# First pass: sixteen of 128 quarter blocks turned by VectorE in 32x32 blocks instead of by TensorE

## The diff under test

Eight half supers (I = 3, 5 in slab 0; 1, 3, 5 in slabs 1 and 2; none in slab 3), each of the two quarters u = 0 and 1, are no longer transposed by PE. The same 512x512 block is loaded a second time into a free ring slot, in a layout in which partition 32a+c holds the rows 32r+c (r = 0 to 15) of the 128 columns of group a, in runs of 128 floats. DVE turns each quarter with one instruction (`turn`), 32x32 blocks, into `stage`. The rows of a turned block then lie on the partitions in another order, so `q_product` takes its weights from copies of `h_hi`/`h_lo` in that order (through HBM), four stores take the place of one, and the column sums are gathered separately. ACT makes the `hi` of both turned quarters from `stage`, with the column sums; the copy from PSUM falls away for them, and so does DVE's `hi` of quarter u = 0. On DVE the first turn of a half super stands at the end of iteration u = 3 of the super before, the second in iteration u = 0, behind the natural `lo`.

```diff
+    QUADS = {0: (3, 5), 1: (1, 3, 5), 2: (1, 3, 5), 3: ()}
+    QUART = P // 4
...
+        def is_quad(J, q):
+            return q // 4 in QUADS[J] and q % 4 < 2
...
+        def on_act(J, q):
+            return is_quad(J, q) or hi_on_act(q, J == SL - 1)
...
+                if is_quad(J, 4 * I + 2 * h):
+                    sp.wait_ge(t_turned, turned_before(J, 4 * I + 2))
+                    for a in range(4):
+                        rows_a = slice(a * QUART, (a + 1) * QUART)
+                        sp.dma_start(adjT[I // 2, J * TS + a].rearrange("(b c) w -> c b w", c=QUART)[:, :, (I % 2) * BANK:(I % 2 + 1) * BANK],
+                                     stage[rows_a, 0:2, :, :].rearrange("p u b c -> p (u b) c")).then_inc(stored[h], 16)
+                    return
...
+            def load_quad(J, I):
+                if turned_before(J, 4 * I):
+                    sp.wait_ge(t_turned, turned_before(J, 4 * I))
+                src = adj[I * BANK:(I + 1) * BANK, :].rearrange("(r c) k -> c r k", c=QUART)
+                for a in range(4):
+                    first = J * WIDE + a * P
+                    sp.dma_start(quad[a * QUART:(a + 1) * QUART, :, :], src[:, :, first:first + P]).then_inc(quad_in, 16)
...
+                    if is_quad(J, q):
+                        act.wait_ge(t_turned, turned_before(J, q + 1))
+                        act.wait_ge(t_used, g - 1)
+                        for b in range(2):
+                            ins = act.activation(hi[:, 2 + q % 2, b * BANK:(b + 1) * BANK], t_dst(q)[:, b, :], ACT.Copy,
+                                                 accum_out=csq_part[:, J, 2 * u + b, QUADS[J].index(q // 4):QUADS[J].index(q // 4) + 1])
+                        ins.then_inc(t_hi_act, 1)
+                        if first and q % 4 == 1 and q // 4 <= NG - 2:
+                            n = q // 4 + 1
+                            split_h(n, pt[:, n % 2 * BANK:(n % 2 + 1) * BANK], LN0 + n, ACT.Relu)
+                        continue
...
+            def turn(J, q):
+                g = J * SLOTS + q
+                if q % 4 == 0:
+                    dve.wait_ge(quad_in, 64 * (turned_before(J, q) // 2 + 1))
+                    dve.wait_ge(stored[0], stored_before(0, J, q // 4))
+                dve.wait_ge(t_lo, g - 3)
+                b0 = 2 * (q % 4) * QUART
+                dve.transpose(t_dst(q).rearrange("p b (r c) -> p b r c", c=QUART),
+                              quad[:, :, b0:b0 + 2 * QUART].rearrange("p r (b c) -> p b r c", c=QUART)).then_inc(t_turned, 1)
...
+                    if u == 0 and is_quad(J, q + 1):
+                        turn(J, q + 1)
+                    by_act = on_act(J, q)
                     if not by_act:
-                        dve.wait_ge(t_out, 2 * g + 2)
+                        dve.wait_ge(t_out, 2 * evacs_before(J, q + 1))
...
                     dve.tensor_tensor(lo_t, t_dst(q), f32(hi_t), ALU.subtract).then_inc(t_lo, 1)
+                    if u == 3 and q + 1 < SLOTS and is_quad(J, q + 1):
+                        turn(J, q + 1)
...
+                    if is_quad(J, q):
+                        wh, wl = hq_hi[:, J % 2, j * P:(j + 1) * P]
...
-                        if q > 0:
+                        if q > 0 and not is_quad(J, q):
                             transposes(J, q)
```

More of the change, by code:

```diff
@@ L53, in gnn_stack_kernel @@
     adjT_v = adjT.rearrange("s t p c -> p s t c")
+    h_scratch = nc.dram_tensor("h_scratch", [SL - 1, 2, BANK, P], F32, kind="Internal").ap()
     ctx = ExitStack()
@@ L76, in gnn_stack_kernel @@
         keep = nc.alloc_sbuf_tensor_at("keep", [P, KEEP, N], F32, offset=KEEP_AT)
+        hq_hi = nc.alloc_sbuf_tensor_at("hq_hi", [P, 2, BANK], F32R, offset=KEEP_AT)
+        hq_lo = nc.alloc_sbuf_tensor_at("hq_lo", [P, 2, BANK], F32R, offset=KEEP_AT + 2 * BANK * 4)
+        csq_part = sb("csq_part", [P, SL - 1, 4, 3])
+        csq = sb("csq", [P, SL - 1, 4])
+        csn = sb("csn", [P, SL - 1, 4])
         acc = sb("acc", [P, N])
@@ L131, in gnn_stack_kernel @@
         t_lo = sem("t_lo")
+        quad_in = sem("quad_in")
+        t_turned = sem("t_turned")
+        hq_stored = sem("hq_stored")
+        hq_in = sem("hq_in")
+        cs_zero = sem("cs_zero")
+        csq_sum = sem("csq_sum")
+        csq_moved = sem("csq_moved")
+        cs_red = sem("cs_red")
         t_used = sem("t_used")
@@ L242, in hi_on_act, with turned_before, evacs_before, act_his @@
             return q % 4 != 0 if last else q % 2 == 1
-        ACT_HI = SLOTS // 2
+        def is_quad(J, q):
+            return q // 4 in QUADS[J] and q % 4 < 2
+        QUARTERS = [(J, q) for J in range(SL) for q in range(SLOTS)]
+        def turned_before(J, q):
+            return sum(is_quad(*it) for it in QUARTERS[:J * SLOTS + q])
+        def evacs_before(J, q):
+            return J * SLOTS + q - turned_before(J, q)
+        def on_act(J, q):
+            return is_quad(J, q) or hi_on_act(q, J == SL - 1)
+        def act_his(J, q):
+            return sum(on_act(*it) for it in QUARTERS[:J * SLOTS + q + 1])
+        def dve_his(J, q):
+            return J * SLOTS + q + 1 - act_his(J, q)
+        def stored_before(h, J, I):
+            return 16 * (J * SUP + I) + (48 * (turned_before(J, 4 * I) // 2) if h == 0 else 0)
+        quad = raw[:, RING0, :, :].rearrange("p u w -> p (u w)").rearrange("p (r c) -> p r c", c=P)
         LN0, LN1, LN2, LN3 = 0, NG, 2 * NG, 3 * NG
@@ L379, in store_half @@
             def store_half(J, I, h):
-                sp.wait_ge(t_out, (J * SLOTS + 4 * I + 2 * h + 2) * 2)
+                if is_quad(J, 4 * I + 2 * h):
[5 more added lines that the diff above has]
+                    return
+                sp.wait_ge(t_out, evacs_before(J, 4 * I + 2 * h + 2) * 2)
                 src = stage[:, 2 * h:2 * h + 2, :, :].rearrange("p u b c -> p (u b) c")
@@ L384, in store_half, with store_h, load_h @@
                              src).then_inc(stored[h], 16)
+            def load_quad(J, I):
[5 more added lines that the diff above has]
+                    sp.dma_start(quad[a * QUART:(a + 1) * QUART, :, :], src[:, :, first:first + P]).then_inc(quad_in, 16)
+            def store_h(J):
+                sp.wait_ge(hs_lo, 2 * J + 1)
+                gs = slice(2 * J * BANK, (2 * J + 1) * BANK)
+                for i, src in enumerate((h_hi, h_lo)):
+                    sp.dma_start(h_scratch[J, i].rearrange("(t p) d -> p t d", p=P),
+                                 f32(src[:, gs]).rearrange("p (t d) -> p t d", d=P)).then_inc(hq_stored, 16)
+            def load_h(J):
+                sp.wait_ge(hq_stored, 32 * (J + 1))
+                if J >= 2:
+                    sp.wait_ge(t_used, (J - 1) * SLOTS)
+                for i, dst in enumerate((hq_hi, hq_lo)):
+                    for a in range(4):
+                        sp.dma_start(f32(dst[a * QUART:(a + 1) * QUART, J % 2, :]).rearrange("p (b d) -> p b d", d=P),
+                                     h_scratch[J, i, a * P:(a + 1) * P, :].rearrange("(b c) d -> c b d", c=QUART)).then_inc(hq_in, 16)
             def load_pair(oc, kk):
@@ L396, in slab @@
                         load_super(J + 1, 0, guard=True)
+                    if I + 1 in QUADS[J]:
+                        load_quad(J, I + 1)
+                    if (J, I) in ((0, 1), (0, 4), (1, 1)):
+                        store_h(I // 3 if J == 0 else 2)
+                    if (J, I) in ((0, 2), (0, 5), (1, 2)):
+                        load_h(I // 3 if J == 0 else 2)
+                    if last and I == 1:
+                        sp.wait_ge(t_used, (SL - 1) * SLOTS)
                     if last and 1 <= I <= SL:
@@ L401, in slab @@
                     if last and I == SUP - 2:
+                        sp.wait_ge(t_turned, turned_before(SL - 1, SLOTS - 1))
                         load_pair(0, 0)
@@ L452, in _ @@
             for h in range(2):
-                sp.wait_ge(stored[h], 16 * SL * SUP)
+                sp.wait_ge(stored[h], stored_before(h, SL - 1, SUP))
             def load_visit_pair(m):
@@ L483, in _ @@
             pool.memset(ident[:, :], 0.0).then_inc(ident_zero, 1)
+            pool.memset(cs_part[:, :, :], 0.0).then_inc(cs_zero, 1)
             pool.wait_ge(ident_zero, 1)
@@ L521, in _, with move_sums @@
                 norm_factors(g % 2, LN0 + g)
+            def move_sums(J):
+                pool.wait_ge(csq_sum, J + 1)
+                for a in range(4):
+                    for b in range(4):
+                        ins = pool.tensor_copy(csn[b * QUART:(b + 1) * QUART, J, a:a + 1], csq[a * QUART:(a + 1) * QUART, J, b:b + 1])
+                ins.then_inc(csq_moved, 1)
             for J in range(1, SL):
+                move_sums(J - 1)
                 slab(J - 1)
@@ L606, in slab @@
                         natural_hi(J, q + 1, first)
+                    if is_quad(J, q):
[9 more added lines that the diff above has]
+                        continue
                     if not (first and q < 4):
```

(54 more changed lines are left out.)

## The program it belongs to

```python
h = relu(layernorm(x));  x = x + (adj / rowsum(adj)) @ h @ W_in + (adj.T / colsum(adj)[:, None]) @ h @ W_out
h = relu(layernorm(x));  x = x + (adj.T @ h) / colsum(adj)[:, None]
h = relu(layernorm(x));  x = x + concat([h, adj @ h], 1) @ W_l2
h = relu(layernorm(x));  n1 = silu((adj @ h) @ W3 + b3);  x = x + silu((adj @ n1) @ W3 + b3)
```

## Where the time went without the edit

| | |
|---|---|
| median of 3 runs | 1251.53 us (1251.39 to 1255.62) |
| profiled execution | 1250.52 us, span 1248.7 us |
| PE busy | 1231.1 us (99%) |
| DVE busy | 978.7 us (78%) |
| ACT busy | 891.4 us (71%) |
| DMA moved | 362.17 MB, mean 290 GB/s |
| PE transposes of the first pass (L1205) | 133.6 us, 1024 instructions |
| chain that ended last, share by engine | PE 87%, DVE 6%, ACT 3% |

### Its profile

How to read it: one execution, slowest core, us unless ns; L and a number is a source line. 1 busy time by engine, 2 the same in 40 slices (tenths; PEclk the granted TensorE clock), 3 DMA queues, 4 the chain that set the end, 5 groups by cost and what they waited for, 6 DMA issues and landing times.

```text
span 1248.7 us, 16403 instructions
## 1 busy us (share of the span) xinstructions
PE 1231.1 (99%) x6124; PEld 1026.7 (82%) x6124; DVE 978.7 (78%) x1262; ACT 891.4 (71%) x1474; POOL 131.7 (11%) x164
## 2 busy tenths in 40 slices
PE   8999999999999999999999999999999999999998
PEld 7888888888888887778888888888887888888886
DVE  7998777787777888998989989565647954549887
ACT  5777777777777887888888787565537844458774
POOL 2000000000000322202222222020101000000000
PEclk9999999999999999999999999999999999999999
DMA  9777777878887988899889999675657975768794
GB/s 308 286 292 286 284 275 270 294 267 285 298 300 280 333 290 304 315 359 346 319 327 347 342 350 352 244 286 204 244 192 245 358 254 214 265 247 303 292 385 165
DMA packets 116687, 362.17 MB, mean 290 GB/s; under 512 B 5760, under 2 KB 12672, under 8 KB 116608
## 3 DMA queue, kind: packets, MB, share of 16 engines
q1 hardware_dynamic: 112384, 359.03, 79.0%
q10 hardware_dynamic: 4224, 2.10, 0.6%
HBM read 291.90 MB, written 69.21 MB: 289 GB/s over the span
## 4 chain that ended last, share of the span: by engine, by line
PE 87%; DVE 6%; ACT 3%; POOL 1%; issue 1%; DMA 1%; SPq 0%; ACTq 0%; DVEq 0%; POOLq 0%
PE psP L1156 22%; PE psT L1156 11%; PE psP L1158 11%; PE psT L1205 8%; PE psQ L1156 7%; PE psT L1158 5%; PE psQ L1130 5%; PE psQ L1132 4%; PE psQ L1131 4%; PE psQ L1158 3%; PE psE L1167 3%; DVE lo L1071 1%; DVE lo L919 1%; DVE lo L1042 1%; ACT hi L621 1%
## 5 line engine op out<-in xcount | busy, mean ns | idle before, releaser
L1071 DVE TENSOR_TENSOR lo<-raw,hi 128x1024 fp32r<-128x1024 f32 x231 | 278.3, 1231 | 102.3 <-ACT hi L725 101.8
L725 ACT ACTIVATE hi<-raw 128x1024 fp32r<-128x1024 f32 x231 | 241.0, 1057 | 125.6 <-PE psP L1158 69.4
L919 DVE TENSOR_TENSOR lo<-stage,hi 128x1024 fp32r<-128x1024 f32 x128 | 156.2, 1221 | 69.0 <-ACT hi L621 68.1
L1156 PE MATMUL psP<-hi,h_hi 128*128 128x512 f32 x496 | 166.2, 416 | 4.2 <-DVE lo L850 4.0
L850 DVE TENSOR_TENSOR lo<-raw,hi 128x1024 fp32r<-128x1024 f32 x128 | 155.8, 1217 | 3.7 <-ACT hi L586 3.7
L613 ACT ACTIVATE stage<-psT 128x512 f32<-128x512 f32 x256 | 148.9, 587 | 10.4 <-PE psT L1205 10.1
L1156 PE MATMUL psP<-lo,h_hi 128*128 128x512 f32 x496 | 154.5, 393 | 0.0
L1158 PE MATMUL psP<-hi,h_lo 128*128 128x512 f32 x496 | 153.5, 391 | 0.0
L621 ACT ACTIVATE hi<-stage 128x1024 fp32r<-128x1024 f32 x72 | 76.2, 1058 | 99.6 <-PE psQ L1132 99.3
L586 ACT ACTIVATE hi<-raw 128x1024 fp32r<-128x1024 f32 x128 | 134.3, 1049 | 6.5 <-DMA raw<-in_adj_dram 3.6
L1042 DVE TENSOR_TENSOR lo<-raw,hi 128x1024 fp32r<-128x1024 f32 x104 | 124.9, 1232 | 11.6 <-ACT hi L693 11.1
(11 more groups left out here) (203 smaller groups left out, 2024.8 us busy)
## 6 DMA issues: line engine op xcount, KB each, us to landing
raw<-adjT_scratch SPq DMA_DIRECT2D x144, 1024.0 KB, 5.0
raw<-in_adj_dram SPq DMA_DIRECT2D x122, 1024.0 KB, 7.4
adjT_scratch<-stage SPq DMA_DIRECT2D x64, 1024.0 KB, 5.2
keep<-in_adj_dram SPq DMA_DIRECT2D x4, 1024.0 KB, 11.8
keep<-adjT_scratch SPq DMA_DIRECT2D x3, 1024.0 KB, 4.9
raw<-in_adj_dram SPq DMA_DIRECT2D x4, 512.0 KB, 6.5
out_dram<-x ACTq DMA_DIRECT2D x8, 256.0 KB, 4.3
acc<-adjT_scratch SPq DMA_DIRECT2D x1, 1024.0 KB, 6.9
```

The lines of the kernel that those rows point to most:

```text
L725: act.activation(hi_at(place2(n)), tile2(n), ACT.Copy).then_inc(a_hi, 1)
L919: dve.tensor_tensor(lo_t, t_dst(q), f32(hi_t), ALU.subtract).then_inc(t_lo, 1)
L1071: dve.tensor_tensor(lo_at(place2(n)), tile2(n), f32(hi_at(place2(n))), ALU.subtract).then_inc(a_lo, 1)
L1156: pe.matmul(dst[:, b, :], wh, m[:, half[b]], start=opens, stop=False)
```

## Expected

PE sets the first pass's pace, but DVE was expected to cancel its 16.5 us saving; terms of 8 x 0.8, 2 x 1.3 and 2 x 1 gave 11 us, or 8. Forecast 1260 us, 1250 to 1270 in 8 cases of 10.

## On the chip

Change in run time: +2.0%.

With the change the kernel takes 1279.05 us (1277.86 to 1283.34, 4 runs) against 1251.46 us before, measured beside it: a ratio of 1.0202, 95% interval 1.018 to 1.0223. It is 27.6 us slower. The profiled execution spans 1277.3 us, 28.6 us more than before.

A forecast was written before the change was run, and what follows sets the result against it.

The forecast's parts named there:

- the sum of the forecast: First pass: 8 x 0.8 + 2 x 1.3 + 2 x 1 = 11 us slower at 1.2 us a turn, 8 at a somewhat shorter turn.
- The loads fall in supers where the queues have room: First pass, DMA queues: the extra 8 MB of loads fit, as DMA is 0.77 busy; no time was added for them.
- PE saves nothing, because the turn stands between the two `lo`s: Start of turned half supers: DVE's first turn delays the natural `lo`; none of PE's 16.5 us remains, PE starts 0.6 us later.
- that term: Turned half supers: the loss from DVE and ACT work, 11 us at 1.2 us a turn, 8 at a somewhat shorter one.
- the scaled additions: DVE, super 1 of slabs 1 and 2: four additions of 0.343 us in each of two iterations, about 1.3 us more.
- the layer norms: Slab 0: they cost about 1 us more each, entered in the sum as 2 x 1 us.
- 3 x 0.8: Each turned half super: 0.8 us lost, from PE starting 0.6 us later and 0.2 us for ACT's halves of `hi`.
- the extras: First pass: 2 x 1.3 us for scaled additions in slabs 1 and 2, 2 x 1 us for layer norms in slab 0.
- 16.5 + 11: First pass: 16.5 us of transposes taken off PE, none expected to remain as a saving, and 11 us of forecast loss.

## Looking back

### Why the prediction was wrong

The direction was right, the size was not: 1260 us was forecast, with 1250 to 1270, and 1279 us came, 27.6 us slower than before where the sum of the forecast had 8 to 11.

**The main cause.** The change loads 8 MB of the matrix a second time, and copies weights through HBM, in a pass where the DMA engines were already 0.77 busy. In the super before a turned one they are full. DVE's first block transpose (turn) of a half super writes into a buffer that an earlier store must have left, and at one such place, in the third slab, that store took 11.71 us to land where 5.2 us were usual. In six of the eight half supers DVE waits, 10.5 us in all, PE waits behind it, and after five of these waits, of 2.78 to 4.32 us, TensorE's clock falls to half. With the second loads made for one half super of eight the kernel took 1261.88 us; with the weight copies left out as well 1255.58 us, a ratio of 1.0016 to the kernel before, where the change has 1.0202. So the added transfers, with what follows from them, make about 1.9 of the 2.0 per cent. In the first pass alone the loss went from 25.6 to 7.9 us without the seven loads, and to 4.0 us without the copies too; the 3.9 us of the copies lie in slab 0.

**"The loads fall in supers where the queues have room"**: this step failed; it put the transfers at nothing. It was read from a mean share of 0.77 over 140 us, and the weight copies, 3 MB, were not counted at all. Each super moves 4 MB (2 loaded, 2 stored), and a fifth MB in a single super filled the engines (a share of 1.08 over the length of one super, 0.81 before). Larger pieces with the same bytes changed nothing (1276.75 us). Issued behind the store instead of ahead of it, the load itself came late (1269.41 us). Whichever of the two stood behind came late, so the question was not whether there is room on average, but what stands behind the new load, and who waits for that. The Trainium skill, "DMA: Bandwidth & Descriptors", section Two DMAs through the same engine are not ordered, says that within one queue of one engine descriptors start in order; the late store behind the load (11.71 us) agrees with it.

**The clock** stood nowhere in the sum. The forecast itself let PE wait at each turned half super, but priced the work after a wait as before it. In the trace two matmuls took 1.06 us after a wait of 2.78 us and 0.63 us before it, and the granted clock was 0.94 and 0.96 over two stretches of 140 us, about 14 us by estimate. When PE was given 128 useless transposes, as many as the change saves, in the turned half supers, the kernel became faster, 1269.64 us, and the clock in these stretches rose to 0.98 and 1.00; part of that gain may come from DVE, which waited 6.5 instead of 10.5 us for stores there.

**"PE saves nothing, because the turn stands between the two `lo`s"**: right. The turn took 1.24 us (1.2 supposed). In the two half supers where no store was late, PE's tile product of quarter u = 1 began 4.63 us after ACT's last transposed `hi`, 4.15 us before the change: 0.48 us later, 0.6 forecast. With one second load of eight and no weight copies PE's waits still grew by 14.9 us, as much as its 128 transposes are worth (16 times 0.87 to 1.03 us).

**The size of that term** was too large: 11 us were forecast for DVE and ACT, of which 1.3 us for the scaled additions in each super 1 and 1 us for the layer norms in each turned super of slab 0. With one second load of eight and no weight copies the first pass ended 4.0 us later and the whole kernel took 0.16% more, about 2 us. That is at most 0.5 us for each of eight half supers, and slabs 1 and 2 lost 1.3 and 1.4 us, where 3 x 0.8 + 1.3 = 3.7 us each had been forecast: the extras do not show. That PE's waits grew by about as much in the end as the forecast had it (4.0 to 29.1 us, against 16.5 + 11) is chance: 10.5 us of DVE's waiting for stores took the place of the extras.

Putting both turns behind the natural `lo`, with all transfers, gave 1264.23 us: late store and order act together. Taking away the transfers removes nearly all of the loss, another order more than half. Of the 28.6 us of the profiled pair, 3.0 lie behind the first pass, in passes that the change does not touch: they took 751.1 us before and 754.1 after, and 751.3 to 758.2 us in the six kernels of the experiments, so these 3 us are no more than what those passes vary by from one kernel to the next. Why they vary stays open.

### What to carry to other kernels

Taking work off the engine that sets the pace pays only if whoever supplies it next has slack at that very place; here DVE had 22% idle on average and none between two `lo`s. A second copy of data in another layout is paid for in the queue: look for the store or load that stands behind it and for the engine that works in order and waits for that transfer. And if a forecast leaves waits of about 2 us and more on TensorE, allow for matmuls behind some of them at half the clock; here that was about 14 of 27.6 us.

### What the runs showed of the hardware

VectorE's block transpose of 128x1024 float32 takes 1233 to 1246 ns, as much as a subtraction with two inputs of that size (1213 and 1221 ns in the mean) and not as little as the cast (693 ns). Loads in pieces of 512 bytes and of 4 KB to the same 32 partitions landed equally late (10.4 and 10.6 us for 256 KB in full queues). The issue of one such load held the issuing queue for 0.56 to 3.66 us when the engines were full, where the median issue of a 1 MB store took 0.37 us. TensorE's clock fell after five waits of 2.78 to 4.32 us in the kernel after, and not after one of 2.71 us. The length of the wait alone does not decide: in the other runs it fell after waits of 1.81, 1.94 and 2.06 us and held after 2.49 and 2.81 us.
